# Two-instruction VectorE passes beside the gathers, and a rearranged path behind them, in a sampled-attention kernel

**Trace summary.** One profiled execution on the slowest core, in us unless ns is written; L12 is line 12 of the kernel. 1 busy time (PEld: TensorE's weight loads), 2 busy tenths in 40 slices (PEclk: granted clock), 3 DMA queues, 4 the chain that ended last, 5 costly groups with the idle time before them and its releaser, 6 DMA issues.

```text
span 379.7 us, 6487 instructions
## 1 busy us (share of the span) xinstructions
PE 230.7 (61%) x2330; PEld 192.1 (51%) x2330; DVE 271.7 (72%) x688; ACT 137.4 (36%) x464; POOL 196.0 (52%) x169
## 2 busy tenths in 40 slices
PE   0080897001988786368675574887549587999600
PEld 0080786000877686368574463776546245766300
DVE  0199872999788869552876868677886998888670
ACT  0111332000223321115571643349965645566400
POOL 1005070678877877777777777300009046738900
PEclk9999999655799996959796969799856969899955
DMA  9989990238953323333336353441358820000096
GB/s 132 169 305 156 200 246 21 75 105 212 328 162 96 92 89 101 107 98 111 101 111 147 96 147 98 111 85 32 61 135 188 178 54 0 2 1 2 1 205 237
DMA packets 59775, 45.56 MB, mean 120 GB/s; under 512 B 37792, under 2 KB 54048, under 8 KB 59360
## 3 DMA queue, kind: packets, MB, share of 16 engines
q1 hardware_dynamic: 51584, 28.04, 34.5%
q0 software_dynamic: 6144, 16.79, 14.7%
q10 hardware_dynamic: 2016, 0.33, 1.1%
HBM read 28.49 MB, written 16.65 MB: 119 GB/s over the span
## 4 chain that ended last, share of the span: by engine, by line
POOL 32%; PE 28%; DVE 17%; issue 13%; DMA 5%; ACTq 1%; ACT 1%; DVEq 0%; POOLq 0%
POOL ring L446 23%; POOL xn L446 9%; PE ps_t L871 6%; DVE bn L632 5%; PE ps_q L871 5%; DMA bc1c<-in_bc 3%; DVE vpr L827 2%; PE ps_s L1067 2%; PE ps_y L871 2%; DVE bns L784 2%; PE ps_t L1067 2%; PE ps_y L1067 2%; PE ps_t L960 2%; ACTq L492 1%; PE ps_q L1067 1%
## 5 line engine op out<-in xcount | busy, mean ns | idle before, releaser
L446 POOL DMA_INDIRECT ring<-quads,idx x92 | 97.1, 1055 | 40.6 <-issue 27.1
L534 ACT COPY xt<-ps_t 128x512 f32<-128x512 f32 (+1 forms) x80 | 40.2, 502 | 93.8 <-PE ps_t L922 86.1
L446 POOL DMA_INDIRECT xn<-quads,idx x36 | 37.6, 1044 | 11.0 <-issue 11.0
L922 PE MATMUL ps_t<-kc,xn 128*128 128x128 f32 x100 | 19.1, 292 | 35.7 <-DVE xn L680 20.7
L871 PE MATMUL ps_q<-kvw,xt 128*128 128x128 f32 x256 | 40.3, 310 | 0.0
L871 PEld LDWEIGHTS ps_q<-kvw,xt 128*128 128x128 f32 x256 | 37.8, 227 | 0.1
L871 PE MATMUL ps_q<-comb,xt 128*128 128x228 f32 x128 | 32.2, 377 | 7.6 <-DVE vpr L695 7.6
L922 PEld LDWEIGHTS ps_t<-kc,xn 128*128 128x128 f32 x100 | 13.6, 151 | 38.1 <-DVE xn L680 20.9
L458 POOL TENSOR_TENSOR qt<-xr,st 128x1024 f32<-128x1024 f32 x4 | 9.2, 2346 | 44.6 <-DVE st L654 44.6
L995 PE MATMUL ps_t<-kc,xn 128*128 128x128 f32 x64 | 14.5, 392 | 27.6 <-DVE xn L764 27.6
L922 PE MATMUL ps_t<-kc,ring 128*128 128x128 f32 x92 | 18.6, 337 | 20.5 <-DVE ring L733 20.2
(11 more groups left out here) (196 smaller groups left out, 554.8 us busy)
## 6 DMA issues: line engine op xcount, KB each, us to landing
quads<-xn SPq DMA_DIRECT2D x12, 512.0 KB, 8.4
xr<-in_x SPq DMA_DIRECT2D x4, 1024.0 KB, 16.1
x_dram<-xr SPq DMA_DIRECT2D x16, 256.0 KB, 4.4
vpr<-in_rel_bias SPq DMA_DIRECT2D x1, 2048.0 KB, 8.1
vpr<-x_dram SPq DMA_DIRECT2D x8, 256.0 KB, 5.0
vpr<-x_dram SPq DMA_DIRECT2D x2, 1024.0 KB, 9.9
out<-vpr SPq DMA_DIRECT2D x2, 1024.0 KB, 9.0
out<-vpr SPq DMA_DIRECT2D x8, 256.0 KB, 5.1
```

What stands on the lines that cost most here:

```text
L446: nc.gpsimd.indirect_dma_start(to[:, k].rearrange("p q f -> p (q f)"), None, quads[h].rearrange("(t c) f -> t (c f)", c=2), bass.IndirectO ...
L534: nc.scalar.copy(xt[:, n % 2, 0:k].rearrange("p k c -> p (k c)"), ps_t[:, t % 2, 0:k * P]).then_inc(t_free, 1)
L922: ins = nc.tensor.transpose(o[:, P * k:P * k + P], row, ident)
```

**Timings so far.**

- median of 3 runs: 384.64 us (383.58 to 386.02)
- the profiled execution: 381.56 us, its span 379.7 us
- mean granted TensorE clock: 0.842 of full speed
- busy: PE, DVE, ACT, POOL: 230.7, 271.7, 137.4, 196.0 us
- gathers on POOL (L446): 92 of 1055 ns and 36 of 1044 ns, 0.30 us between two of them
- DVE weighting pass (L731), 128x1024: 32 of about 1221 ns, then 692 ns of adding (L733)
- mix of one unit (64 matmuls) at 246.34 us: 1.14 us
- 4 of a turn's 8 transposes at 269.50 us: 0.66 us
- granted clock 250 to 270, 270 to 280, 280 to 290 us: 1.00, 0.68, 0.50
- 8 fillers, opening of banks, first scan step: 321.98, 323.89, 325.48 us

**Reference program.**

```
x = x + conv_branch(ln_c(x))                 # x: (4, 64, 64, 64) float32
  q      = Wq xn + bq;  offset = 5 tanh(Wc2 (conv5x5(q) + bc1))
  xs     = bilinear samples of xn at (grid + offset), zeros outside
  k, v   = Wk xs + bk,  Wv xs + bv + rel_bias
  scores = q k^T / 8 for each of 4 * 64 heads (64 x 64);  attn = softmax(scores)
  out    = (attn v) Wo^T + bo
t = tokens(x)                                # (4, 4096, 64)
t = t + ffn(ln_t(t))
  wx     = batch_norm(ln_t(t) W^T)           # mean, var over all 16384 tokens
  y_n    = sigmoid(wx_n + y_(n-1) V^T)       # a scan along the tokens
```

**Patch.** The weighting pass of `sample` and, for images 2 and 3, each of the two passes of `norm1` are issued as two instructions over half of the rows. `keep_warm(n)` now takes a count and stands in three more places: ahead of three turns, ahead of product group 8, and, in other counts, about the batch-norm matmul; these matmuls of the identity write a bank that nothing reads. The normalisation of the last unit is cut in two about the residual of the unit before. The batch-norm statistics of the two partition halves are averaged in one matmul of two columns (mean and mean square) in place of two matmuls in sequence, and the epsilon goes in as the bias of the square root. The final sum of images 0 and 1 is made and stored in 8 parts in place of 4, and the stores of images 2 and 3 are issued by ScalarE.

```diff
@@ -31,7 +31,7 @@
 LEN = N // J
 BURN = 10
 AHEAD = 3
-PARTS = 4
+PARTS = 8
 AGREE = 2.0 ** -19
 TOKENS = N * N
 IMAGE = TOKENS - N
@@ -127,7 +127,8 @@
               ("turn", u + 1), ("exp1", u + 2), ("scores", u + 3), ("softmax", u + 3), ("bn2", 0, 3),
               ("mix", u + 1), ("normalise", u + 2), ("residual", u + 1), ("exp0", u + 3),
               ("variance2", 0), ("turn", u + 2), ("exp1", u + 3), ("deviation2", 0),
-              ("mix", u + 2), ("residual", u + 2), ("normalise", u + 3), ("inverse2", 0), ("turn", u + 3),
+              ("mix", u + 2), ("normalise", u + 3, 0), ("residual", u + 2), ("normalise", u + 3, 1),
+              ("inverse2", 0), ("turn", u + 3),
               ("mix", u + 3), ("residual", u + 3)]
     steps += [("bn2", 1, part) for part in range(4)] + [("variance2", 1)]
     for g in range(8):
@@ -238,6 +239,7 @@
         bqc, bc1c = sb("bqc", [N, 1]), sb("bc1c", [N, 1])
         bkr, bvr = sb("bkr", [P, N]), sb("bvr", [P, N])
         bor = sb("bor", [P, N])
+        eps = sb("eps", [P, 1])[:]
         gam, bet = sb("gam", [P, 1]), sb("bet", [P, 1])
         bns = sb("bns", [P, 16, 6])
         bn = sb("bn", [P, 10])
@@ -389,9 +391,6 @@
             sp.wait_ge(x2_out[1], 32 * NU)
             for s in range(2):
                 sp.dma_start(x2n[1][N * s:N * s + N], x2_dram[2 + s]).then_inc(x2_in[1], 16)
-            sp.wait_ge(added[1], LEN)
-            for s in range(2):
-                sp.dma_start(out[2 + s], x2n[1][N * s:N * s + N]).then_inc(stored, 16)
             for c in range(PARTS):
                 e = slice(N // PARTS * c, N // PARTS * (c + 1))
                 sp.wait_ge(added[0], c + 1)
@@ -417,6 +416,7 @@
             nc.gpsimd.memset(taps[:, :, 0:2], 0.0).then_inc(pool_chain, 1)
             nc.gpsimd.memset(taps[:, :, N + 2:PAD], 0.0).then_inc(pool_chain, 1)
             nc.gpsimd.memset(spare, 1.0).then_inc(pool_chain, 1)
+            nc.gpsimd.memset(eps, BN_EPS).then_inc(zeros_set, 1)
             nc.gpsimd.memset(zeros[:], 0.0).then_inc(zeros_set, 1)
 
             pool.wait_ge(mean_ready, 1)
@@ -585,8 +585,9 @@
                 if step[0] in part:
                     part[step[0]](*step[1:])
 
-            act.wait_ge(bn_dve, 3)
-            nc.scalar.activation(bn[:, 6:7], bn[:, 5:6], ACT.Sqrt).then_inc(std_ready, 1)
+            act.wait_ge(zeros_set, 2)
+            act.wait_ge(bn_dve, 2)
+            nc.scalar.activation(bn[:, 6:7], bn[:, 4:5], ACT.Sqrt, bias=eps, scale=-1.0).then_inc(std_ready, 1)
             nc.scalar.activation(spare, spare, ACT.Sigmoid)
 
             act.wait_ge(yb_set, 4)
@@ -597,9 +598,12 @@
                     nc.scalar.activation(y, gate(n, h).rearrange("p (j e) -> p j e", j=J),
                                          ACT.Sigmoid).then_inc(y_done[h], 1)
 
+            act.wait_ge(added[1], LEN)
+            for s in range(2):
+                act.dma_start(out[2 + s], x2n[1][N * s:N * s + N]).then_inc(stored, 16)
+
             act.wait_ge(verdict, 4)
             with act.If(act.value_load(verdict_i[0:1, 0:1]) != 0):
-                act.wait_ge(added[1], LEN)
                 with act.Fori(0, N) as rnd:
                     with act.Fori(0, N) as f:
                         act.wait_ge(redo_w, rnd * N + f + 1)
@@ -675,10 +679,14 @@
                 inverse(h)
 
             def norm1(h, c):
-                rows = slice(16 * c, 16 * c + 16)
-                link(nc.vector.tensor_tensor(xn[:, h, rows], xr[:, h, rows], row(st[:, h, 5], 16), ALU.subtract))
-                nc.vector.tensor_tensor(xn[:, h, rows], xn[:, h, rows], row(st[:, h, 7], 16),
-                                        ALU.mult).then_inc(xn_ready, 1)
+                n = 1 + h
+                parts = [slice(16 * c + 16 // n * k, 16 * c + 16 // n * (k + 1)) for k in range(n)]
+                for rows in parts:
+                    ins = nc.vector.tensor_tensor(xn[:, h, rows], xr[:, h, rows], row(st[:, h, 5], 16 // n), ALU.subtract)
+                link(ins)
+                for rows in parts:
+                    ins = nc.vector.tensor_tensor(xn[:, h, rows], xn[:, h, rows], row(st[:, h, 7], 16 // n), ALU.mult)
+                ins.then_inc(xn_ready, 1)
 
             def q_evacuate(g):
                 h, k = g // NG, g % NG
@@ -728,8 +736,13 @@
                 h, k = g // NG, g % NG
                 n, rg = place(g)
                 dve.wait_ge(gathered[n], landed(g))
-                link(nc.vector.tensor_tensor(
-                    rg, rg, wt[:, h, GA * k:GA * k + GA].unsqueeze(3).to_broadcast([P, GA, 4, N]), ALU.mult))
+                for half in range(2):
+                    rows = slice(GA // 2 * half, GA // 2 * half + GA // 2)
+                    a = GA * k + GA // 2 * half
+                    ins = nc.vector.tensor_tensor(
+                        rg[:, rows], rg[:, rows],
+                        wt[:, h, a:a + GA // 2].unsqueeze(3).to_broadcast([P, GA // 2, 4, N]), ALU.mult)
+                link(ins)
                 nc.vector.tensor_tensor(rg[:, :, 0:2], rg[:, :, 0:2], rg[:, :, 2:4], ALU.add).then_inc(xs_ready, 1)
 
             def kv_evacuate(g):
@@ -755,8 +768,8 @@
                 link(nc.vector.tensor_reduce(m, sc, AX.X, ALU.max))
                 nc.vector.tensor_scalar(m, m, -SCALE, None, ALU.mult).then_inc(max_ready, 1)
 
-            def normalise(u):
-                for s in range(2):
+            def normalise(u, *half):
+                for s in half or range(2):
                     dve.wait_ge(exp_done, 2 * u + s + 1)
                     tile = pr[:, u % 2, s].rearrange("p m r j -> p (m r) j")
                     dn = den[:, u % 2, s]
@@ -794,20 +807,18 @@
 
 
             dve.wait_ge(bns_done, 16)
-            nc.vector.bn_aggr(bn[:, 0:2], bns[:].rearrange("p i k -> p (i k)")).then_inc(bn_dve, 1)
-            dve.wait_ge(bn_dve, 1)
+            link(nc.vector.bn_aggr(bn[:, 0:2], bns[:].rearrange("p i k -> p (i k)")))
+            nc.vector.scalar_tensor_tensor(bn[:, 1:2], bn[:, 0:1], bn[:, 0:1], bn[:, 1:2],
+                                           ALU.mult, ALU.add).then_inc(bn_dve, 1)
             dve.wait_ge(bn_pe, 1)
-            link(nc.vector.tensor_copy(bn[:, 2:3], ps_s[:, 0, 0:1]))
-            link(nc.vector.tensor_tensor(bn[:, 3:4], bn[:, 0:1], bn[:, 2:3], ALU.subtract))
-            nc.vector.scalar_tensor_tensor(bn[:, 4:5], bn[:, 3:4], bn[:, 3:4], bn[:, 1:2],
-                                           ALU.mult, ALU.add).then_inc(bn_dve, 1)
-            dve.wait_ge(bn_pe, 2)
-            nc.vector.tensor_scalar(bn[:, 5:6], ps_s[:, 1, 0:1], BN_EPS, None, ALU.add).then_inc(bn_dve, 1)
+            link(nc.vector.tensor_copy(bn[:, 2:4], ps_q[:, 1, 0:2]))
+            nc.vector.scalar_tensor_tensor(bn[:, 4:5], bn[:, 2:3], bn[:, 2:3], bn[:, 3:4],
+                                           ALU.mult, ALU.subtract).then_inc(bn_dve, 1)
+            link(nc.vector.tensor_scalar(bn[:, 5:6], bn[:, 2:3], -1.0, None, ALU.mult))
             dve.wait_ge(std_ready, 5)
             link(nc.vector.reciprocal(bn[:, 7:8], bn[:, 6:7]))
             link(nc.vector.tensor_tensor(bn[:, 8:9], bn[:, 7:8], gam[:], ALU.mult))
-            link(nc.vector.tensor_tensor(bn[:, 3:4], bn[:, 2:3], bn[:, 8:9], ALU.mult))
-            link(nc.vector.tensor_tensor(bn[:, 9:10], bet[:], bn[:, 3:4], ALU.subtract))
+            link(nc.vector.scalar_tensor_tensor(bn[:, 9:10], bn[:, 5:6], bn[:, 8:9], bet[:], ALU.mult, ALU.add))
 
             def seed(n, h):
 
@@ -891,9 +902,17 @@
 
             comb_w = comb[:].rearrange("p s c -> p (s c)")
 
+            def keep_warm(n, o=ps_y[:, 1, 2 * P:3 * P]):
+
+                for _ in range(n):
+                    mm(o, ident, ident)
+
             def turn_product_rows(g):
 
                 h = g // 8
+                if g == 8:
+                    pe.wait_ge(y_free, 2 * NU)
+                    keep_warm(28)
                 if h == 0:
                     pe.wait_ge(ln2_first, g // 2 + 1)
                 else:
@@ -989,8 +1008,10 @@
 
             def turn(u):
                 for n in range(2):
+                    o = slot(t_use["turn", u] + n)
+                    if u > NU and n == 0:
+                        keep_warm((6, 14, 8)[u - NU - 1], o[:, 0:P])
                     pe.wait_ge(p_ready, 2 * u + n + 1)
-                    o = slot(t_use["turn", u] + n)
                     for m in range(4):
                         ins = nc.tensor.transpose(o[:, P * m:P * m + P],
                                                   pr[:, u % 2, n, m].rearrange("p r j -> p (r j)"), ident)
@@ -1021,33 +1042,22 @@
 
             avg = kc[:, K_AVG:K_AVG + P]
 
-            def keep_warm():
-
-                for _ in range(2):
-                    mm(ps_y[:, 1, 2 * P:3 * P], ident, ident)
-
             def open_bank(n, h):
 
                 if n >= 4:
                     pe.wait_ge(y_done[h], n - 3)
```

(14 more changed lines are left out.)

**After the run.** The edit saved 3.8% of the run time.

The changed kernel takes 370.45 us (median of 4 runs, 369.03 to 370.72), the kernel before 385.02 us in the same comparison (383.58 to 386.02). The ratio is 0.9617, with a 95% interval from 0.9576 to 0.9657: 14.6 us less. Those runs were made in later comparisons, in which the kernel before took 384.06 or 383.71 us.

A forecast was written before the change was run, and what follows sets the result against it. GpSimd's gathers bound the kernel up to 240 us, then a serial chain; 1 + 3.5 + 0.9 + 1.6 + 2 = 9.0 us of 384.6, part not arriving, gave 376.5 us, between 372.0 and 380.5.

The forecast's parts named there:

- the halved VectorE passes: Gathers on GpSimd: about 13 us are stretches; halves counted as 1 us of gain, up to 5 us possible.
- The turns and mixes at the low clock, and the half normalisation ahead of the residual: Last two units: about 2.7 us if fillers hold the clock, 0.8 us for the half normalisation; 3.5 us together.
- The product behind norm2: Behind norm2: the product comes warm, but VectorE's 16 statistics of 0.62 us follow closely; 0.9 us of gain.
- The batch-norm chain: Batch norm: one matmul trip, four small VectorE operations and part of the fillers go; 1.6 us of gain.
- The stores at the end: End: eight parts and a ScalarE queue let stores begin near 358.6 instead of 360.60, at about 230 GB/s; 2 us.

**Why the prediction was too cautious.**

Predicted were 376.5 us, between 372.0 and 380.5; 370.45 us were measured. The direction was right. The gain was 14.6 us from 385.02 us, where 8.1 us from 384.6 had been forecast, because one term was sized at a ninth of what it was; another had the wrong sign.

**The main cause: the halved VectorE passes, 8.7 us of the gain.** With only these halves put into the kernel before, it took 375.4 us instead of 384.1 us; with whole passes put back into the changed kernel, it took 379.0 us instead of 370.45 us. GpSimd's gathers set the pace for some 170 us, and a gather that begins while VectorE runs a `tensor_tensor` of over 0.5 us with both inputs in SBUF waits for that instruction. It then ends 0.81 to 0.83 us after the instruction does. Its own unhindered time is 0.95 us, so that it loses up to 1.03 us. Passes half as long shorten the wait, and with it the gather stage: with whole passes in the changed kernel the 128 gathers took 14.9 us beyond their unhindered time and the stage 174.6 us, with halves 6.7 us and 166.4 us.

The Trainium skill, page "SBUF — State Buffer", section "Who interferes with whom", says that a VectorE instruction with two SBUF inputs contends with a GpSimd instruction that reads SBUF, as its second input comes through a read interface that both share. The traces agree: with the corner weights of images 0 and 1 read from PSUM, whole passes of 1.21 us stretched none of the 15 gathers that began in them, and the kernel took 378.8 us instead of 383.7 us.

**The step that failed** was "halving the passes pays only if GpSimd gets in between the halves; the halves stand as close, so I count 1 us of gain". It rested on one gather that began at 87.83 us, 0.03 us before one pass ended, while the next had begun at 87.78, and that waited for the end of the next. That row can't tell an engine that waits inside a pass and is passed over at its end from one that arrives when the next pass has taken its place. Gathers of the changed kernel that began early in a first half tell them apart: one began at 102.60 us in the first half of a pair, and it ended 0.82 us after that half and only 0.22 us after the second, so it had got in while the second half ran. The prediction named 5 us as possible, and had priced the whole stretch at 13 us; only the share it would recover was wrong.

**The turns and mixes at the low clock, and the half normalisation ahead of the residual**: 3.5 us forecast (the prediction's own prices for two turns and two mixes, 0.7 and 0.9 us each, give 3.1 and not 2.7 us, and so 3.9 us with the half normalisation). From the softmax of the last unit but one to the last residual the trace of before has 26.8 us and that of the changed kernel 23.4 us, 3.4 us less. The granted clock stayed at 1.00 there, and a mix took 1.20 us instead of 2.02. But only 2.7 us of it lie behind the last softmax, where the turns and mixes stand. The other 0.7 us lie ahead of it, where the last unit's scores took 1.14 us instead of 1.94, which the prediction had not counted. So the total came close in part by luck. No run separates the clock from the half normalisation.

**The product behind norm2**: 0.9 us forecast for the warm clock, as VectorE's 16 statistics follow closely. From the last residual to the aggregate's end 1.2 us went (29.8 to 28.7 us). This held about.

**The batch-norm chain**: 1.6 us forecast for one matmul trip, four small operations and part of the fillers. From the aggregate's end to the last sigmoid 37.8 us became 36.2 us, the forecast 1.6 us. The fillers on the chain still took 1.89 us (1.92 before); 1.1 us went ahead of them, with the matmul trip and the small operations, and 0.7 us behind them, where filler matmuls of 0.45 us are gone.

**A loss that was not in the prediction**: from the last gather's end to the softmax of the last unit but one the changed kernel needs 23.5 us where it had been 22.6 us. Its last weighting pass began 2.7 us after the last gather and not 1.8 us, as VectorE was still taking over the product of an earlier group, whose 8 matmuls TensorE ran at a granted clock of 0.50.

**The stores at the end** were to gain 2 us by beginning earlier. They began 1.8 us earlier, and the stage became 0.5 us longer. The step that failed is that the same rate was assumed for stores of half the size: 4.2 MB took 21.35 us from the first store on, at 196 GB/s, where it had been 19.1 us, at 220 GB/s. With four parts and everything else as changed it took 18.8 us, and the last stage 20.5 instead of 22.2 us. Whether the number of stores acts through their issue, their rows of 2 KB or the way they share the 16 DMA engines with ScalarE's two was not tried.

The rate was known only for stores of 256 KB and 1 MB; no row of the kernel before had one of 128 KB.

**What to carry to other kernels.**

Where GpSimd's indirect gathers set the pace, look in the timeline at what VectorE runs when a gather is longer than the shortest. If it is a long pass with two SBUF inputs, cut it in two, or put the small input in PSUM; but try the size, since with four pieces this kernel was 3.1 us slower than with two, though only 1.6 us of that lay in the gather stage. A single row that fits two mechanisms is a reason to widen the range on the side where most of the stretch could be won back. Don't cut a store into smaller ones to start it earlier, unless the smaller ones are seen to move at the same rate.

**What the runs showed of the hardware.**

- In the trace of before, 41 gathers began inside a `tensor_tensor` of two SBUF inputs and over 0.5 us long. Of these 29 were stretched and ended 0.81 to 0.83 us after the pass that held them; the other 12 began in its last 0.14 us or, once, in its first 0.02 us. Of 34 that began inside a VectorE instruction with an input in PSUM none was stretched, a maximum over 128x1024 among them.
- Two SBUF inputs are not the only form that holds a gather. In the changed kernel one that began at 143.40 us, inside a `tensor_scalar` with a single input in SBUF, took 1.01 us and ended 0.82 us after it (lines below); four other traces show the same. It costs 0.06 us here, as the instruction is short.

```profile
143.29 0.29 DVE L728 TENSOR_SCALAR hat<-hat 128x256 f32<-128x256 f32 x1
143.40 1.01 POOL L446 DMA_INDIRECT xn<-quads,idx  x1 [0.30 <-issue]
```

- A gather that began only 0.04 us ahead of such a pass was not stretched (85.33 against 85.38 us, and 86.59 against 86.63), and the pass took its usual 1.22 or 1.23 us: the conflict lies in the first moments of a gather, and VectorE lost nothing by it there. The one pass of before in whose first 0.02 us a gather began (179.16 us) took 1.27 us.
- The Trainium skill, page "SBUF — State Buffer", section "A bandwidth-pool intuition that's wrong (but worth ruling out)", states for a DMA of GpSimd's behind a VectorE copy that it is blocked until about 115 ns after VectorE's end. Here the gather instruction ended about 820 ns after the `tensor_tensor` that held it, so all but some 130 of its own 947 ns came after that end. What is measured is not the same, and for this kernel the 820 ns stand.
